# Householder loop: rescaling corrections on ScalarE, a dot product scaled by the reciprocal, and an earlier wait in short rows

**Profile.** One profiled execution on the slowest core, in us unless ns is written; L12 is line 12 of the kernel. 1 busy time (PEld: TensorE's weight loads), 2 busy tenths in 40 slices (PEclk: granted clock), 3 DMA queues, 4 the chain that ended last, 5 costly groups with the idle time before them and its releaser, 6 DMA issues.

```text
span 509.0 us, 6491 instructions; the slowest of 8 cores (507.1 to 509.0 us)
## 1 busy us (share of the span) xinstructions
PE 236.1 (46%) x964; PEld 183.5 (36%) x964; DVE 449.8 (88%) x3278; ACT 137.5 (27%) x663; POOL 130.0 (26%) x231
## 2 busy tenths in 40 slices
PE   2344555555534443443222225307788810258974
PEld 1233333333322332332222223105677710146863
DVE  5999999999999999999898989997999999984556
ACT  1233222222323323222222221502544410004243
POOL 4222222222222222222222221402555500011311
PEclk9999999999999999999999999856898855559997
DMA  6600000000000000000000000000000000000001
GB/s 148 133 2 1 1 1 1 1 1 1 1 1 2 1 1 1 1 1 1 2 1 1 1 1 1 0 1 0 3 0 1 0 0 1 0 1 1 0 2 41
DMA packets 5149, 4.48 MB, mean 9 GB/s; under 512 B 466, under 2 KB 4084, under 8 KB 5108
## 3 DMA queue, kind: packets, MB, share of 16 engines
q1 hardware_dynamic: 5108, 4.08, 3.7%
HBM read 3.56 MB, written 0.52 MB: 8 GB/s over the span
## 4 chain that ended last, share of the span: by engine, by line
DVE 78%; issue 6%; POOL 6%; PE 5%; ACT 3%; DVEq 1%; POOLq 0%; ACTq 0%
DVE junk_v L844 6%; DVE terms L996 5%; DVE xrow L851 5%; POOL norm L410 5%; DVE polys L1001 5%; DVE BQ L784 3%; DVE BQ L788 3%; DVE hc L845 3%; DVE hc L837 3%; DVE upd L849 3%; DVE inv_gam L836 3%; DVE zt L816 3%; ACT junk_a L291 3%; DVE dxs L824 3%; DVE hc L847 2%
## 5 line engine op out<-in xcount | busy, mean ns | idle before, releaser
L557 PE MATMUL bank<-BQ,prod 128*128 128x127 f32 (+62 forms) x252 | 86.9, 442 | 177.7 <-DVE zt L816 177.7
L557 PEld LDWEIGHTS bank<-BQ,prod 128*128 128x128 f32 x252 | 63.1, 311 | 206.0 <-DVE zt L816 205.0
L410 POOL TENSOR_TENSOR norm<-sumsq,half_col 128x1 f32<-128x1 f32 x126 | 72.6, 576 | 230.3 <-ACT junk_a L291 230.3
L291 ACT ACTIVATE junk_a<-xrow 128x127 f32<-128x127 f32 (+62 forms) x126 | 32.3, 256 | 218.7 <-DVE xrow L851 217.6
L590 PE MATMUL bank<-hid,WihT 128*128 128x128 f32 (+3 forms) x144 | 43.2, 463 | 7.4 <-POOL hid L423 5.7
L317 ACT ACTIVATE gates<-bank,b_col 128x128 f32<-128x128 f32 (+3 forms) x72 | 26.7, 426 | 46.5 <-PE bank L590 29.4
L590 PEld LDWEIGHTS bank<-hid,WihT 128*128 128x128 f32 x144 | 31.9, 244 | 15.3 <-POOL hid L423 6.3
L784 DVE SCALAR_TENSOR_TENSOR BQ<-xrow,upd,BQ 128x127 f32<-128x127 f32 (+62 forms) x126 | 35.3, 280 | 0.0
L788 DVE SCALAR_TENSOR_TENSOR BQ<-xrow,upd,BQ 128x127 f32<-128x127 f32 (+62 forms) x126 | 34.9, 277 | 0.0
L851 DVE SCALAR_TENSOR_TENSOR xrow<-xrow,hc,bank 128x127 f32<-128x127 f32 (+62 forms) x126 | 34.7, 275 | 0.0
L293 ACT ACTIVATE junk_t<-xrow 128x126 f32<-128x126 f32 (+62 forms) x126 | 30.1, 239 | 0.0
(11 more groups left out here) (374 smaller groups left out, 653.4 us busy)
## 6 DMA issues: line engine op xcount, KB each, us to landing
xs<-in_x SPq DMA_DIRECT2D x2, 256.0 KB, 4.0
out<-wnat SPq DMA_DIRECT2D x4, 128.0 KB, 1.9
W_sb<-in_L_gnn_W SPq DMA_DIRECT2D x1, 192.0 KB, 3.6
Wqkv_sb<-in_L_gnn_Wqkv SPq DMA_DIRECT2D x1, 192.0 KB, 3.5
Wg_sb<-in_L_gnn_Wg SPq DMA_DIRECT2D x2, 64.0 KB
W_sb<-in_L_gnn_W SPq DMA_DIRECT2D x2, 64.0 KB, 3.4
adj_sb<-in_adj SPq DMA_DIRECT2D x1, 64.0 KB, 1.9
Wo_sb<-in_L_gnn_Wo SPq DMA_DIRECT2D x1, 64.0 KB, 3.2
```

The costliest lines, as they stand in the source:

```text
L291: act.activation(junk_a[:, q:N], xrow[k % 2][:, q:N], ACT.Square, scale=0.5, accum_out=sumsq[:, :])\
L410: pool.tensor_tensor(norm[:, :], sumsq[:, :], half_col[:, :], ALU.pow).then_inc(norm_done, 1)
L557: pe.matmul(bank_y[k % 2][:, q:N], prod[:, z:z + 1].broadcast_to([N, N]), BQ[:, 0, q:N], start=True, stop=True)\
```

**Timings so far.**

| | before |
|---|---|
| Time, median of 3 runs | 511.04 us (510.96 to 513.5) |
| Profiled execution: its own time / span of its slowest core | 510.7 us / 509.0 us |
| Busy: VectorE / TensorE / ScalarE / GpSimd | 449.8 / 236.1 / 137.5 / 130.0 us |
| Chain of waits that ended last | VectorE 78%, issue 6%, GpSimd 6%, TensorE 5%, ScalarE 3% |

**Reference program.**

```python
def _L1_gnn_ref(features, A, W1, b1, W2, b2):
    deg = jnp.sum(A, axis=0) + jnp.sum(A, axis=1) - jnp.diagonal(A)
    d_inv_sqrt = jnp.where(deg > 0, jax.lax.rsqrt(deg), 0.0)
    L_norm = d_inv_sqrt[:, None] * (jnp.diag(deg) - A) * d_inv_sqrt[None, :]
    _, U = jnp.linalg.eigh(L_norm)
    agg = jnp.einsum('mn,bnd->bmd', U.T, features)
    h = jax.nn.relu(agg @ W1 + b1)
    return jnp.einsum('nm,bmd->bnd', U, h @ W2 + b2)
...
    x = _layernorm(x + _L0_gnn_ref(x, adj, ...))   # two convolutions, then LSTMs
    x = _layernorm(x + _L1_gnn_ref(x, adj, ...))   # with the eigenvectors
    x = _layernorm(x + _L2_gnn_ref(x, L2_gnn_W, adj, L2_gnn_bias))
    x = _layernorm(x + _L3_gnn_ref(x, adj, ...))   # attention
```

**Change tried.**

- VectorE's product `step_y = minus_vy * c` goes: the dot product of y with the reflector now takes the negated reciprocal `minus_c` as its scalar, so that its sum is the step. It therefore stands behind the reciprocal, and `diff` stands ahead of it.
- ScalarE gets the corrections of every fourth step (of `prod` and of the scale `inv_gam`). The reciprocal of the scale stays on VectorE but moves to the end of the step before.
- The fixed factor 4 is carried by the sum of squares: ScalarE forms `sumsq4`, which feeds the root, and then, in every step, a new one-column activation `quarter` gives `sumsq`; it stands between the two sums of squares and waits for the first. The other factors of 4 go.
- In rows of fewer than 64 elements (q from 64 on) the wait for y stands ahead of the reciprocal, in longer rows ahead of the dot product.
- Behind the loop a few constants change, and the search gets one more small instruction.

```diff
@@ ScalarE, in the loop
+                def quarter():
+                    act.wait_ge(sumsq_done, k + 1)
+                    act.activation(sumsq[:, :], sumsq4[:, :], ACT.Copy, scale=0.25).then_inc(sumsq_set, 1)
+
                 act.wait_ge(x_ready, k + 1)
                 if q < SUMS_ON_VECTOR:
-                    act.activation(junk_a[:, q:N], xrow[k % 2][:, q:N], ACT.Square, scale=0.5, accum_out=sumsq[:, :])\
+                    act.activation(junk_a[:, q:N], xrow[k % 2][:, q:N], ACT.Square, scale=2.0, accum_out=sumsq4[:, :])\
                         .then_inc(sumsq_done, 1)
-                act.activation(junk_t[:, q + 1:N], xrow[k % 2][:, q + 1:N], ACT.Square, scale=0.5, accum_out=tail[:, :])\
+                    quarter()
+                act.activation(junk_t[:, q + 1:N], xrow[k % 2][:, q + 1:N], ACT.Square, accum_out=tail[:, :])\
                     .then_inc(tail_done, 1)
...
+                if k % RESCALE == RESCALE - 1:
+                    act.wait_ge(w_ready, k + 1)
+                    act.activation(prod[:, 1:2], prod[:, 2:3], ACT.Copy, scale=inv_gam[:, k:k + 1]).then_inc(prod_set, 1)
+                    act.wait_ge(beta_set, k // RESCALE + 1)
+                    act.activation(inv_gam[:, k + 1:k + 2], beta_big, ACT.Copy, scale=gam_rep[:, k:k + 1])\
+                        .then_inc(gamma_set, 1)
@@ GpSimd, in the loop
-                pool.tensor_tensor(norm[:, :], sumsq[:, :], half_col[:, :], ALU.pow).then_inc(norm_done, 1)
+                pool.tensor_tensor(norm2[:, :], sumsq4[:, :], half_col[:, :], ALU.pow).then_inc(norm_done, 1)
@@ VectorE, in the loop
-                    at_z = update_Q(before, k - 1)
-                if rescale:
-                    at_z = own(v.reciprocal(gamma, inv_gam[:, k:k + 1]))
+                    at_Q = update_Q(before, k - 1)
...
                 if k > 0 and k % RESCALE == 0:
-                    v.wait_ge(hh_own, own(v.tensor_scalar(inv_gam[:, k:k + 1], beta_big, gam_rep[:, k - 1:k], SCALE,
-                                                          ALU.mult, ALU.mult)))
-                at_g = own(v.scalar_tensor_tensor(at_least, inv_gam[:, k:k + 1], -SCALE * ZERO, pivot, ALU.mult, ALU.is_le))
+                    v.wait_ge(gamma_set, k // RESCALE)
+                at_g = own(v.scalar_tensor_tensor(at_most, inv_gam[:, k:k + 1], -ZERO, pivot, ALU.mult, ALU.is_gt))
...
+                own(v.scalar_tensor_tensor(dxs[:, q:N], Bm[:, q:N], 1.0, x_q, ALU.mult, ALU.mult, accum_out=prod[:, 0:1]))
+                v.wait_ge(hh_own, at_g)
+                own(v.scalar_tensor_tensor(half_turned, at_most, -0.5, pivot, ALU.add, ALU.mult))
+                v.wait_ge(tail_done, k + 1)
+                at_signs = own(v.scalar_tensor_tensor(flipped, tail[:, :], NONE, at_most, ALU.is_le, ALU.not_equal))
+                v.wait_ge(norm_done, k + 1)
+                v.wait_ge(hh_own, at_signs)
+                ins = v.scalar_tensor_tensor(beta, flipped, -0.5, norm2[:, :], ALU.add, ALU.mult)
...
+                v.wait_ge(sumsq_set, k + 1)
+                at_bv = own(v.scalar_tensor_tensor(minus_bv, norm2[:, :], half_turned, sumsq[:, :], ALU.mult, ALU.subtract))
+                v.wait_ge(*beta_made)
+                own(v.tensor_tensor(pivot, pivot, beta, ALU.subtract))
+                v.wait_ge(hh_own, at_bv)
+                if q >= Y_BEFORE_NORM:
+                    v.wait_ge(y_done, k + 1)
+                at_c = own(v.reciprocal(minus_c, minus_bv))
+                if rescale:
+                    v.wait_ge(prod_set, k // RESCALE + 1)
                 at_diff = own(v.scalar_tensor_tensor(diff, BQ[:, :, q], beta, prod[:, 0:2], ALU.mult, ALU.subtract))
-                v.wait_ge(hh_own, at_vy)
-                at_step = own(v.tensor_tensor(step_y, minus_vy, c, ALU.mult))
+                if q >= Y_BEFORE_NORM:
+                    v.wait_ge(hh_own, at_c)
+                else:
+                    v.wait_ge(y_done, k + 1)
+                    v.wait_ge(hh_own, at_c)
+                at_step = own(v.scalar_tensor_tensor(junk_v[:, q:N], y, minus_c, x_q, ALU.mult, ALU.mult, accum_out=step_y))
+                if k % RESCALE == RESCALE - 2:
+                    own(v.reciprocal(gam_rep[:, k + 1:k + 2], inv_gam[:, k + 1:k + 2]))
                 v.wait_ge(hh_own, at_diff)
-                v.tensor_tensor(upd[:, :], diff, c.broadcast_to([N, 2]), ALU.mult).then_inc(upd_ready, 1)
+                v.scalar_tensor_tensor(upd[:, :], diff, -1.0, minus_c.broadcast_to([N, 2]), ALU.mult, ALU.mult)\
+                    .then_inc(upd_ready, 1)
                 v.wait_ge(hh_own, at_step)
                 v.scalar_tensor_tensor(nxt[:, q:N], x_q, step_y, y, ALU.mult, ALU.add).then_inc(x_ready, 1)
```

More of the change, by code:

```diff
@@ L40 @@
 RESCALE = 4
-SCALE = 4.0
 SUMS_ON_VECTOR = N
+Y_BEFORE_NORM = N // 2
 E2_MIN = 1e-14
@@ L82, in build @@
         hc = sbuf("hc", [N, 16])
+        at_most, half_turned, flipped, minus_bv, minus_c, step_y, beta_big = (hc[:, i:i + 1] for i in range(7))
+        diff = hc[:, 8:10]
         least_col, half_col = sbuf("least_col", [N, 1]), sbuf("half_col", [N, 1])
         junk_v, junk_a, junk_t = (sbuf(n, [N, N]) for n in ("junk_v", "junk_a", "junk_t"))
-        tail, sumsq, norm = (sbuf(n, [N, 1]) for n in ("tail", "sumsq", "norm"))
+        tail, sumsq4, sumsq, norm2 = (sbuf(n, [N, 1]) for n in ("tail", "sumsq4", "sumsq", "norm2"))
         D_rep, E_rep, NE2 = sbuf("D_rep", [N, N]), sbuf("E_rep", [N, N]), sbuf("NE2", [N, N])
@@ L163, in build @@
             ("x_ready", "w_ready", "tail_done", "sumsq_done", "norm_done", "y_done", "hh_own"))
-        upd_ready, B_updated = sem("upd_ready"), sem("B_updated")
+        upd_ready, B_updated, sumsq_set = sem("upd_ready"), sem("B_updated"), sem("sumsq_set")
+        prod_set, beta_set, gamma_set = sem("prod_set"), sem("beta_set"), sem("gamma_set")
         q_final, qt_done, qt_read = sem("q_final"), sem("qt_done"), sem("qt_read")
@@ L288, in _ @@
                 q = k + 1
+                def quarter():
+                    act.wait_ge(sumsq_done, k + 1)
+                    act.activation(sumsq[:, :], sumsq4[:, :], ACT.Copy, scale=0.25).then_inc(sumsq_set, 1)
                 act.wait_ge(x_ready, k + 1)
                 if q < SUMS_ON_VECTOR:
-                    act.activation(junk_a[:, q:N], xrow[k % 2][:, q:N], ACT.Square, scale=0.5, accum_out=sumsq[:, :])\
+                    act.activation(junk_a[:, q:N], xrow[k % 2][:, q:N], ACT.Square, scale=2.0, accum_out=sumsq4[:, :])\
                         .then_inc(sumsq_done, 1)
-                act.activation(junk_t[:, q + 1:N], xrow[k % 2][:, q + 1:N], ACT.Square, scale=0.5, accum_out=tail[:, :])\
+                    quarter()
+                act.activation(junk_t[:, q + 1:N], xrow[k % 2][:, q + 1:N], ACT.Square, accum_out=tail[:, :])\
                     .then_inc(tail_done, 1)
+                if q >= SUMS_ON_VECTOR:
+                    quarter()
+                if k % RESCALE == RESCALE - 1:
[4 more added lines that the diff above has]
+                        .then_inc(gamma_set, 1)
                 if k in evacuate_at:
@@ L384, in _ @@
                                pattern=[[-1, N]], channel_multiplier=1).then_inc(const_ready, 1)
-            pool.affine_select(out=beside[:, :], in_=beside[:, :], compare_op=ALU.not_equal, fill=SCALE * SPLIT, base=-1,
+            pool.affine_select(out=beside[:, :], in_=beside[:, :], compare_op=ALU.not_equal, fill=SPLIT, base=-1,
                                pattern=[[-1, N]], channel_multiplier=1).then_inc(consts_set, 1)
             pool.wait_ge(consts_set, 10)
-            pool.affine_select(out=beside[:, :], in_=beside[:, :], compare_op=ALU.not_equal, fill=SCALE * SPLIT, base=1,
+            pool.affine_select(out=beside[:, :], in_=beside[:, :], compare_op=ALU.not_equal, fill=SPLIT, base=1,
                                pattern=[[-1, N]], channel_multiplier=1).then_inc(const_ready, 1)
@@ L750, in _ @@
             step(v.tensor_tensor(lap[:, :], lap[:, :], bank[0][:, 0:N], ALU.add))
-            step(v.scalar_tensor_tensor(Bm, lap[:, :], 0.5 * SCALE, beside[:, :], ALU.mult, ALU.add))
+            step(v.scalar_tensor_tensor(Bm, lap[:, :], 0.5, beside[:, :], ALU.mult, ALU.add))
             step(v.tensor_scalar(lap[:, :], lap[:, :], 0.5, None, ALU.mult))
@@ L776, in own @@
                 return own_count
-            at_least, half_turned, flipped, quarter_norm_v, c, minus_vy, step_y, beta_big = (hc[:, i:i + 1] for i in range(8))
-            diff = hc[:, 10:12]
             def update_Q(x_q, k):
@@ L799, in _ @@
                 beta = beta_big if rescale else inv_gam[:, k + 1:k + 2]
-                none = NONE * (SCALE if k < RESCALE else SCALE ** 3)
                 z = 2 if rescale else 1
                 if k > 0:
-                    at_z = update_Q(before, k - 1)
-                if rescale:
-                    at_z = own(v.reciprocal(gamma, inv_gam[:, k:k + 1]))
+                    at_Q = update_Q(before, k - 1)
```

(34 more changed lines are left out.)

**Outcome.** Run time went down by 1.1%.

The changed kernel takes 506.83 us (median of 4 runs, 505.74 to 507.25) against 512.27 us before (4 runs, 510.96 to 514.05): a ratio of 0.9888 (95% interval 0.9847 to 0.993). It is about 1% faster, and lies outside the forecast range of 486 to 503 us.

The account below looks back on a forecast made before the run. The prediction took VectorE's chain of waits in the Householder loop as the bound. It summed 15 + 11 - 7 = 19 us saved, took off a little for new waits, and forecast 494 us, range 486 to 503.

Parts of the forecast that it names:

- the removed product: Householder loop, all 126 steps: dropping the 152 ns product that made the step saves 0.12 us a step, 15 us.
- The quarter: New ScalarE activation delays the tail's sum; slack or idle time absorbs most; gives back 0.06 us a step, 7 us.
- Where the kernel is bound: Householder loop: VectorE carries the chain of waits (78% of the span), so what leaves its recurrence shortens the run.
- The rescaling work: Every fourth step and the one behind lose scale, correction and reciprocal: 0.35 us in each of 31 groups, 11 us.
- strongest way to the other side: Quarter holds up the tail by 0.5 us; sign sets beta 0.25 us late every step; costs 31 against 26, about 516 us.

**Why the prediction was wrong.**

The forecast was 494 us, faster; the kernel got faster, but by about 1% instead of 3%. The loop won 7.7 us where about 19 were forecast. The step of the prediction that failed is the removed product: it was to give 15 us and gave 5.9, because the dot product that took over its work starts later and lasts longer. The rescaling steps gave about what was forecast. The quarter, the small new activation on ScalarE that holds up the sign, took back 8.2 us where 7 were forecast, so that ordinary steps gained almost nothing; with it alone moved behind the tail's sum, the kernel took 497.74 instead of 506.83 us.

- **Where the kernel is bound: right.** VectorE's recurrence sets the length of the loop, and what is won there comes off the end, apart from the last point below.
- **The rescaling work, forecast 11 us: right.** In every fourth step VectorE was to lose the scale, the correction and most of the reciprocal. Before, a rescaling step and the one behind it were longer than the mean of the two ordinary kinds by 0.23 and 0.24 us in long rows and by 0.13 and 0.11 us in short ones. Over 15 and 16 steps of each kind that is 7.0 + 3.8 = 10.8 us. About 0.8 us of it are stalls that fell into four of these steps (24, 36, 83 and 95). Now they are no longer than ordinary steps, and the reciprocal that moved makes its new step only 0.01 us longer.
- **The removed product, forecast 15 us: wrong by 9, the step that failed.** Two things were taken for granted: that what comes off is the product's slot on the engine, 0.12 us a step, and that diff and the dot product only change places and so cost nothing. What the product was worth shows where the quarter is out of the way (moved behind the tail's sum): ordinary steps are 0.02 us shorter than before in long rows and 0.08 us in short ones, 62 x 0.017 + 63 x 0.077 = 5.9 us. The rows account for it. The slot was too small a price: the next row waited for the product's end, and it now starts 0.04 us behind the end of the dot product's sum instead of 0.25, so that 0.21 us came off in each step. Three things ate most of that. First, the dot product used to start 0.14 us behind the reciprocal, in the time in which diff is now done, and diff used to run while the sum was on its way; now the dot product starts 0.20 us behind the reciprocal in short rows, 0.06 us later. Second, in long rows it starts 0.27 us behind it, since a second wait (for y, beside that for the reciprocal) stands directly ahead of it. With the wait for y ahead of the reciprocal in these rows too, the kernel took 504.75 us: 0.07 us were saved there, but y comes so late that 0.04 us were lost at the reciprocal. Third, with its factor read from memory the dot product takes 0.06 us longer. So 0.21 - 0.06 - 0.06 = 0.09 us are left in short rows and 0.21 - 0.13 - 0.06 = 0.02 us in long ones.

The page's rows of the dot product, before and then changed (count | busy us, mean ns | idle):

```profile
L844 DVE SCALAR_TENSOR_TENSOR junk_v<-bank,xrow 128x127 f32<-128x127 f32 (+62 forms) x126 | 28.4, 225 | 0.1
```

```profile
L862 DVE SCALAR_TENSOR_TENSOR junk_v<-bank,hc,xrow 128x127 f32<-128x127 f32 (+62 forms) x126 | 35.8, 284 | 0.0
```

That price of 59 ns stood in the trace of the kernel before, in the rows (20 to 290 us) of the product for TensorE (L816), which takes a constant in three steps of four and a factor from memory, gam_rep, in the fourth:

```profile
L816 DVE SCALAR_TENSOR_TENSOR zt<-BQ,xrow 128x123 f32<-128x123 f32 (+41 forms) x84 | 18.7, 223 | 0.0
...
L816 DVE SCALAR_TENSOR_TENSOR zt<-BQ,gam_rep,xrow 128x120 f32<-128x120 f32 (+27 forms) x28 | 7.9, 281 | 0.0
```

The same instruction takes 223 ns with a constant and 281 ns with a factor from memory. With the dot product put back to a constant and the product restored, the kernel took 515.64 us, 8.8 us more than the changed kernel. Its loop was 9.3 us longer, of which 3.6 us are stalls in every sixth step that the changed kernel hardly has; the other 5.7 us agree with the 5.9 above.

- **The quarter, forecast 7 us given back: nearly right in size, with an error in short rows.** The quarter stands ahead of the tail's sum, which the sign needs. The delay of the tail's sum was forecast at 0.25 to 0.3 us and is 0.24 us (its end moved from 0.98 to 1.23 us after a long row's start). In long rows the slack of 0.2 us took up most of it, and the sign starts 0.07 us later. The error was in short rows, where 0.28 us of idle time were to take up most of the delay. The sign starts 0.21 us later there, ends just when the root does (both 1.25 us after the row's start), and hands over more slowly: beta starts 0.03 us after the root but 0.10 us after the sign. So beta comes 0.08 us later in ordinary short rows too. The idle time was compared with the delay alone, not with the delay, the sign and its handover. So what the prediction held as its strongest way to the other side came true in part: the sign does set beta in every step, but beta comes 0.08 us late and not 0.25. Moving the quarter behind the tail's sum gave 8.2 us of the loop back.

The terms nearly close: 10.8 + 5.9 - 8.2 = 8.5 us, and 7.7 us were measured in the loop. With the quarter out of the way, rescaling steps of long rows are still 0.04 us longer than ordinary ones, which is 0.6 us of the difference.

- **Behind the loop, not forecast: about 3.5 us more on the slowest core, most of it the clock and not the change.** There the changed kernel took 201.0 us against 197.5 before, and on its own fastest core, core 3, 195.3 us. In the windows view, core 1 (the slowest) and then core 3, with the granted clock of TensorE third from the end:

```profile
450.00:475.00 25.00, 24.57 (x147) 21.37 (x147) 12.47 (x61) 7.65 (x12) 7.02 (x6) 0.80 0.00 1
```

```profile
450.00:475.00 25.00, 21.50 (x158) 18.19 (x157) 11.83 (x52) 8.83 (x14) 7.86 (x7) 1.00 0.00 1
```

Core 3 had the full 2.4 GHz in this stretch and did more matmuls in less time; core 1 had 0.80 of it. Both run the same program, and from 410 to 430 us both stood at 0.50 (1.2 GHz) with TensorE idle. The kernel before has such cores too: in ten of its 13 executions beside the experiments some cores have a mean granted clock under 0.90, but its profiled execution has none (0.906 to 0.910). Cores under 0.90 took 511.4 us before and 504.4 us changed, the others 508.2 and 501.4 us (medians). So the lower clock costs about 3 us in either kernel, and at the same clock the change is worth 7 us, near the 7.7 us of the loop; the rest, about 1 us behind the loop, is not explained.

On the price of the quarter, the Trainium skill, "ScalarE: Activation LUTs", section "What ACT_TABLE_LOAD costs", gives an activation with constants 186 ns + 0.833 ns per element and adds about 93 ns for each operand read per partition. The trace is near it: the quarter took 204 ns on average (187 ns once it was moved behind the tail's sum), and the rescaling correction of `prod`, which reads its scale from memory, 281 ns. The delay that counted was larger than the quarter, though, because it also waits for the first sum to be written: it starts 0.03 us behind that sum's end.

**What to carry to other kernels.**

An engine that is idle two thirds of the time can still hold the end: before a small instruction is put ahead of a result that the busy engine waits for, compare its delay with the slack up to the next start, including everything between that result and the instruction that follows. When an instruction is folded into another, price the new form by a row with the same kind of operand, and redraw the order of what overlaps. In a chain where each instruction waits for the one before, a product that disappears is worth the time from the end of its input to the start of what waited for it (here 0.25 us, now 0.04), less what the new order and the new form add.

**What was unexpected of the hardware.**

- A scalar_tensor_tensor of VectorE with a sum takes 58 to 59 ns longer when its factor is read from memory (223 to 281 ns, and 225 to 284 ns).
- A second wait directly ahead of an instruction of VectorE cost 0.07 us, although what it waited for was there 0.3 us earlier (from diff to the dot product 0.187 against 0.120 us). It isn't the price of every second wait. Beta waits for the root first and for the sign second: it starts 0.10 us behind the end of the sign where that comes last, but 0.03 us behind the end of the root where that comes 0.2 us after the sign (short rows before the change). The dot product of the changed kernel, in long rows, waits for y and then for the reciprocal, which comes last, and starts 0.11 us behind it; in short rows, with the one wait, 0.04 us. Whether another order of the waits saves this was not tried.
- With the product restored, every sixth step of the loop from step 25 on was 0.1 to 0.37 us longer, 4.6 us in all, at the same steps on two cores. All 17 go with an 8 KB packet of the DMA queue "instruction", which starts within 0.55 us of the start of the step's new row. In the changed kernel the steps that stall are 64, 83, 102 and 121, and with the early wait in all rows 7, 26 and 45 as well: 19 apart, again with such a packet each. There such packets start every six or seven steps, so only some of them go with a stall. That the stalls come of loading the program fits this but was not tested, and why only some packets go with one is open.
- The lower clock came to pairs of neighbouring cores (0 and 1, 2 and 3, and so on), not to single ones: in all 17 executions of the two kernels named above, the two cores of a pair were either both under 0.90 or both above.
